# A graph layer's edge loop on one core: gathers written out, a large load issued earlier, selections moved ahead of the last filter

## The chip, the cores and the metric

The kernel runs on one core of one Trainium2 chip. The metric is the device time of one execution in microseconds (us). The core has five engines that run side by side and wait for each other through semaphores: TensorE (PE, with its weight loads as PEld), VectorE (DVE), ScalarE (ACT), GpSimd (POOL) and SyncE (SP), whose work here is issuing DMAs. All DMAs, whoever issues them, are moved by 16 DMA engines.

## The reference, cut to what matters

```
h1  = x @ aw_W + aw_b                                  # 3125 nodes, 256 features
C   = 0.5 * (cos(edge_weight * pi / 10) + 1)           # 53125 edges, sorted by dst
Wf  = ssp(ssp(edge_attr @ m1_W + m1_b) @ m2_W + m2_b) * C[:, None]
msg = h1[src] * Wf
agg = segment_sum(msg, dst)
out = ssp(agg @ o1_W + o1_b) @ o2_W + o2_b
y   = layernorm(x + out)                               # ssp(v) = softplus(v) - log 2
```

Everything is float32. The edges are padded to 53248.

## The kernel before

Nodes are cut into 25 tiles of 128 (`NTILES`), edges into 416 tiles of 128. Four edge tiles are a group, so there are 104 groups (`NG`), numbered 0 to 103. The order on every engine is written out by hand; nothing is scheduled.

**Node features.** PE computes h1 in 13 units (`UNITS`) of two node tiles each (line 508) into PSUM banks 4 to 7; DVE adds the bias and copies to SBUF (line 774); SP stores each unit to a DRAM table (line 275). After unit 7 (`H1_BEFORE_M1` is 8) PE computes the first filter layer of groups 0 and 1 (`m1`, line 524), then the other five units. Then it writes zeros to banks 4 to 7 with four matmuls (line 644, signal `banks_open`), after which ACT lays the bias of the second layer there (`lay_bias`, line 395).

**The edge loop.** A group's work is spread over several steps. In step s, PE runs `m2(s)` (line 539, 64 short matmul instructions), `m1(s+2)` (line 524), `sum_tiles(s-2)` (line 559: messages times selection) and `place_tiles(s-3)` (line 572). ACT runs exp and ln of the second layer of group s-1 (lines 389, 402), exp and ln of the first layer of group s+1 (lines 377, 382) and `lay_bias(s+1)`. DVE runs `copy_tiles(s-3)` (line 832), the three small instructions that make group s-1's selection (`match_own`, `place_own`, `weigh_own`: lines 811, 818, 823), `add_own(s-4)` (line 805), `filt(s-1)` (line 787), `act1(s+1)` (line 764) and `message(s-1)` (line 795: filter times gathered rows, both in SBUF). Steps 4 to 99 are hardware loops of four steps on PE, ACT and DVE.

**Gathers.** POOL issues four indirect DMAs for a group (line 340), each fetching 128 rows of 1 KB from the table into one of four message buffers. It may start group g when group g-4 has been summed (`msg_read`), and group 0 when the whole table is stored. Since the loop runs with a changing group number, the indices of 16 tiles at a time are first copied to `idx_now` (line 323).

**SP's queue.** After the table's 13 stores SP loads the edge attributes, 256 KB for two groups at a time (`attributes`, line 280), each after the `m1` that frees its buffer. Groups 4 and 5 are the first that are loaded so. After six such loads it loads o1_W, o2_W and then x (line 289, 3200 KB in one DMA).

**The end.** After the gathers POOL adds o2_b to x (line 358, 25 instructions). For the last group filter and message are made in halves (`last_messages`). PE runs 12 matmuls on zeros (line 550) before the last sum. Then seven chunks of nodes go through `o1` (line 666), exp, clamp, ln and max on ACT and DVE, `o2` (line 678) and the layer norm.

Of the kernel before, what the change touches and what calls it, by code (L numbers as in the profile page):

```python
# [31 lines left out]
I32 = mybir.dt.int32  # L32
F32R = mybir.dt.float32r
ALU = mybir.AluOpType
# [22 lines left out]
def gnn_resnorm_kernel(nc, x, xT, attrT, src, dst, dst_groups, edge_weight,  # L57
# [12 lines left out]
    H1_BEFORE_M1 = UNITS - 5  # L70
    CHUNKS = (NTILES + TILES - 1) // TILES
    assert KF == 2 and NG % UNROLL == 0 and N + WIN <= NP + WIN and NWIN * WIN == NP

    with ExitStack() as ctx:
# [63 lines left out]
        idx_now = sb("idx_now", [P, 2, UNROLL * TILES], I32)  # L138
# [14 lines left out]
        half_one = sb("half_one", [P, 1])  # L153

# [38 lines left out]
        idx_ready = sem("idx_ready")  # L193
# [42 lines left out]

        def count(g, half):
            return g + 1 + (half or 0)
# [8 lines left out]
        def _(sp):  # L247
# [24 lines left out]
            for u in range(UNITS):  # L272
# [3 lines left out]
                             h1_sb[:, 2 * u:2 * u + n, :]).then_inc(h1_stored, 16)  # L276
            def attributes(q, k):
# [11 lines left out]
            sp.dma_start(z[:, :, :], x.rearrange("(t p) f -> p t f", p=P)).then_inc(x_loaded, 16)  # L289
# [19 lines left out]
        def _(pool):  # L309
# [9 lines left out]
            BLOCK = UNROLL * TILES  # L319

            def copy_indices(n, c):

                pool.tensor_copy(idx_now[:, c, :], src_sb[:, bass.ds(n * BLOCK, BLOCK)]).then_inc(idx_ready, 1)

            def gather(g, k, n, last=False):

                if k % UNROLL == 0:
                    pool.wait_ge(idx_ready, n + 1)
                if k % UNROLL == 2 and not last:
                    for i in range(UNROLL):  # L330
                        if positive(n):
                            pool.wait_ge(gathered[i], n * (16 * TILES))
                    copy_indices(n + 1, 1 - k // UNROLL)
                read = g - 3 if isinstance(g, int) else nc.snap(g - 3)
                pool.wait_ge(h1_stored, 16 * UNITS)
                if positive(read):
                    pool.wait_ge(msg_read, read)
                for j in range(TILES):
                    i = k % UNROLL * TILES + j
                    pool.indirect_dma_start(msg[:, k % UNROLL, j * F:(j + 1) * F], None, h1_table,  # L340
                                            bass.IndirectOffsetOnAxis(idx_now[:, k // UNROLL, i:i + 1], 0))\
                        .then_inc(gathered[k % UNROLL], 16)

# [3 lines left out]
            for k in range(turn):  # L347
                gather(k, k, k // UNROLL)
# [703 lines left out]
```

## Time and profile before

| what | us |
|---|---|
| median of 3 runs (662.32 to 663.09) | 662.42 |
| the profiled execution | 662.57 |
| its span | 660.6 |
| PE busy | 630.4 (95%) |
| ACT busy | 561.1 (85%) |
| DVE busy | 547.6 (83%) |
| POOL busy | 455.2 (69%) |

The profiled execution is 0.15 us above the median; 1.97 us of it lie outside the span. The span falls into three stretches: about 38 us of loads and node features, the edge loop up to about 600 us, and the output stage. A busy PE is not a PE at its peak, since the ends of matmuls are modelled; what counts is who waits for whom.

### The profile page before, as it was taken

What the parts mean: (1) busy time and instruction counts of PE and PEld (TensorE: products, weight loads), DVE (VectorE), ACT (ScalarE), POOL (GpSimd) and SP (SyncE); (2) the same over time, 40 slices, a digit from 0 to 9 for tenths busy, and PEclk for the clock granted to TensorE, in tenths of its full rate; (3) what the DMA queues carried; (4) which work ended last, traced back from release to release, by engine and by line L of the source; (5) the groups of instructions that cost most, each with busy time, mean ns of one, the idle gap of its engine ahead of it and who ended that gap; (6) DMA issues with size and microseconds to landing.
All of it is one profiled execution on the core that took longest, in us unless ns stands there. A gap on an engine that the chain in (4) does not pass through costs nothing. (4 is left out here: it accounts for less than half of the span.)

```text
span 660.6 us, 25789 instructions
## 1 busy us (share of the span) xinstructions
PE 630.4 (95%) x10266; PEld 385.2 (58%) x10268; DVE 547.6 (83%) x991; ACT 561.1 (85%) x587; POOL 455.2 (69%) x476
## 2 busy tenths in 40 slices
PE   6989999999999999999999999999999999987992
PEld 5856655556555555555555555555555555553671
DVE  3548897998888888888888888888888888874785
ACT  3169998999999999999999999999999999961564
POOL 3057777777777777777777777777777777789000
PEclk9999999999999999999999999999999999996997
DMA  8644468343434344443434344343434444330022
GB/s 260 243 117 125 136 194 277 112 133 115 131 113 133 114 131 129 115 131 114 132 113 133 115 129 130 114 133 113 133 112 134 114 129 130 101 93 1 25 84 90
DMA packets 40765, 83.91 MB, mean 127 GB/s; under 512 B 8228, under 2 KB 19647, under 8 KB 40743
## 3 DMA queue, kind: packets, MB, share of 16 engines
q0 software_dynamic: 19968, 54.55, 27.7%
q1 hardware_dynamic: 20775, 29.07, 14.3%
q8 instruction: 13, 0.21, 0.1%
q14 instruction: 9, 0.07, 0.0%
HBM read 77.11 MB, written 6.48 MB: 127 GB/s over the span
## 5 line engine op out<-in xcount | busy, mean ns | idle before, releaser
L340 POOL DMA_INDIRECT msg<-h_table,idx_now x416 | 424.3, 1020 | 153.1 <-issue 115.9
L539 PE MATMUL psum<-m_sb,a 128*32 128x256 f32 x6656 | 378.3, 379 | 1.2 <-ACT psum L395 1.2
L539 PEld LDWEIGHTS psum<-m_sb,a 128*32 128x32 f32 x6656 | 210.8, 110 | 125.3 <-issue 2.0
L787 DVE SCALAR_TENSOR_TENSOR e<-e,psum 128x1024 f32<-128x1024 f32 (+1 forms) x105 | 127.1, 1211 | 31.6 <-ACT e L402 31.6
L395 ACT ACTIVATE psum<-m_bias 128x1024 f32<-128x1024 f32 x104 | 106.8, 1028 | 36.4 <-DVE e L787 27.3
L764 DVE SCALAR_TENSOR_TENSOR a<-e,psum 128x1024 f32<-128x1024 f32 x104 | 126.2, 1213 | 5.3 <-ACT e L382 5.3
L795 DVE TENSOR_TENSOR msg<-e,msg 128x1024 f32<-128x1024 f32 (+1 forms) x105 | 127.5, 1215 | 3.5 <-DMA msg<-h_table,idx_now 3.1
L402 ACT ACTIVATE e<-e,half_one 128x1024 f32<-128x1024 f32 (+1 forms) x105 | 119.0, 1134 | 0.0
L382 ACT ACTIVATE e<-e,half_one 128x1024 f32<-128x1024 f32 x104 | 118.7, 1142 | 0.1
L524 PE MATMUL psum<-att,m_sb 64*128 64x256 f32 x832 | 117.7, 402 | 0.0
L377 ACT ACTIVATE e<-psum 128x1024 f32<-128x1024 f32 x104 | 106.4, 1023 | 11.6 <-PE psum L524 11.5
L389 ACT ACTIVATE e<-psum 128x1024 f32<-128x1024 f32 (+1 forms) x105 | 105.7, 1007 | 2.8 <-PE psum L539 2.8
L524 PEld LDWEIGHTS psum<-att,m_sb 64*128 64x128 f32 x832 | 71.7, 186 | 47.0 <-issue 42.4
L559 PE MATMUL psum<-msg,own_sel 128*32 128x256 f32 x832 | 66.9, 393 | 6.2 <-DVE msg L795 3.9
L832 DVE COPY tiles_sb<-psum 128x256 f32<-128x256 f32 x104 | 44.1, 424 | 28.2 <-PE psum L559 27.9
L572 PEld LDWEIGHTS psum<-place,tiles_sb 128*32 128x32 f32 x1664 | 39.1, 111 | 18.2 <-issue 1.0
L572 PE MATMUL psum<-place,tiles_sb 128*32 128x64 f32 x1664 | 42.9, 221 | 0.2 <-issue 0.2
L559 PEld LDWEIGHTS psum<-msg,own_sel 128*32 128x32 f32 x832 | 16.6, 108 | 40.7 <-issue 32.7
L508 PE MATMUL psum<-aw_sb,xT_sb 128*128 128x256 f32 x100 | 25.4, 416 | 6.5 <-DMA xT_sb<-in_xT 6.1
L811 DVE TENSOR_TENSOR own_sel<-iota,rel 128x128 f32<-128x128 f32 x104 | 29.8, 287 | 1.9 <-issue 1.9
L823 DVE TENSOR_TENSOR own_sel<-own_sel,cut 128x128 f32<-128x128 f32 x104 | 30.4, 292 | 0.0
L805 DVE TENSOR_TENSOR agg<-agg,psum 128x128 f32 x104 | 29.4, 283 | 0.6 <-PE psum L572 0.5
(72 smaller groups left out, 258.9 us busy)
## 6 DMA issues: line engine op xcount, KB each, us to landing
att<-in_attrT SPq DMA_DIRECT2D x52, 256.0 KB, 2.8
msg<-h_table,idx_now POOLq DMA_INDIRECT x416
z<-in_x SPq DMA_DIRECT2D x1, 3200.0 KB
h_table<-h_sb SPq DMA_DIRECT2D x12, 256.0 KB, 2.7
out<-z SPq DMA_DIRECT2D x5, 512.0 KB
xT_sb<-in_xT SPq DMA_DIRECT2D x1, 1152.0 KB, 10.4
xT_sb<-in_xT SPq DMA_DIRECT2D x2, 512.0 KB, 6.4
xT_sb<-in_xT SPq DMA_DIRECT2D x1, 1024.0 KB, 8.0
```

Of the source, the lines that this page charges most:

```text
L340: pool.indirect_dma_start(msg[:, k % UNROLL, j * F:(j + 1) * F], None, h1_table, bass.IndirectOffsetOnAxis(idx_now[:, k // UNROLL, i:i + 1 ...
L377: nc.scalar.activation(e1[:, b, :], u1[b], ACT.Exp).then_inc(exp1_done, 1)
L382: nc.scalar.activation(e1[:, b, :], e1[:, b, :], ACT.Ln, bias=half_one[:, 0:1]).then_inc(ln1_done, 1)
L389: nc.scalar.activation(part(e2[:, b, :], half), u2_part(b, half), ACT.Exp).then_inc(exp2_done, 1)
L395: nc.scalar.activation(u2[k % 2].rearrange("p a (t f) -> p (a t) f", f=F), m2_bias[:, :].unsqueeze(1).to_broadcast([P, TILES, F]), ACT.Copy)\
L402: nc.scalar.activation(part(e2[:, b, :], half), part(e2[:, b, :], half), ACT.Ln, bias=half_one[:, 0:1])\
L524: last = nc.tensor.matmul(u1[b][:, eh, h * HE:(h + 1) * HE], m1_sb[rows, h * P:(h + 1) * P], att[rows, k // 2, k % 2 * HE:(k % 2 + 1) * HE ...
L539: last = nc.tensor.matmul(u2[b][c:c + TWIN, h, j * F:(j + 1) * F], a1[:, b, e0 + c:e0 + c + TWIN], m2_sb[:, kf, :], start=False, stop=(kf ...
L559: last = nc.tensor.matmul(tile_sum[(k + 1) % 2][j * TWIN:(j + 1) * TWIN, :], own_sel[:, k, j, :], msg[:, k, j * F:(j + 1) * F], start=True ...
L764: nc.vector.scalar_tensor_tensor(out=a1[:, b, :].rearrange("p (h e) -> p h e", h=KF), in0=e1[:, b, :].rearrange("p (h e) -> p h e", h=KF), ...
L787: nc.vector.scalar_tensor_tensor(out=e, in0=e, scalar=LN_MAX, in1=u2_part(b, half), op0=ALU.min, op1=ALU.max).then_inc(wf_ready, 1)
L795: nc.vector.tensor_tensor(rows, part(e2[:, k % 2, :], half), rows, ALU.mult).then_inc(msg_ready, 1)
```

## The change

1. **POOL.** The loop over gathers and the copies to `idx_now` are gone: all 416 indirect DMAs are written out and read their indices straight from `src_sb`.
2. **x plus bias.** The 25 additions leave POOL. DVE makes one of them (`residual`) at the end of each pass of its four-step loop, and the last one after the loop. x is therefore loaded earlier: SP issues it directly behind the table's stores, ahead of the attribute loads.
3. **First bias.** Units 8 to 12 of the node features use banks 6 and 7 alone. PE opens banks 4 and 5 after unit 7, and 6 and 7 after `m2(0)`; ACT lays the bias of group 0 between. `act1(0)` is done after unit 9 and not after unit 11.
4. **Last selections.** The three instructions for group 103 move from `last_messages` to the end of step 103, and the four register loads of window starts are spread over steps 100 to 103.
5. **Forms.** `place_own` is a tensor_tensor and no longer a tensor_scalar, and `copy_tiles` adds a column of zeros and is no longer a copy.

```diff
@@ SP
+            sp.dma_start(z[:, :, :], x.rearrange("(t p) f -> p t f", p=P)).then_inc(x_loaded, 16)
+
             def attributes(q, k):
...
             sp.dma_start(o2_sb[:, :, :], o2_W.rearrange("(k p) f -> p k f", p=P)).then_inc(o_loaded, 16)
-            sp.dma_start(z[:, :, :], x.rearrange("(t p) f -> p t f", p=P)).then_inc(x_loaded, 16)
@@ POOL
+            pool.wait_ge(h1_stored, 16 * UNITS)
+            for g in range(NG):
+                if g >= 4:
+                    pool.wait_ge(msg_read, g - 3)
                 for j in range(TILES):
...
+                    t = g * TILES + j
+                    pool.indirect_dma_start(msg[:, g % 4, j * F:(j + 1) * F], None, h1_table,
+                                            bass.IndirectOffsetOnAxis(src_sb[:, t:t + 1], 0))\
+                        .then_inc(gathered[g % 4], 16)
@@ ACT
+                if edge and s == 0:
+                    act.wait_ge(banks_open, 2)
...
             lay_bias(0, 0)
-            lay_bias(1, 1)
@@ PE
+                    pe.wait_ge(h1_ready, u - 3 if u < H1_BEFORE_M1 else u - 1)
+                bank = psum[:, h1_bank(u), :]
...
+                if edge and s == 0:
+                    pe.wait_ge(h1_ready, UNITS)
+                    open_banks(1)
...
+            pe.wait_ge(h1_ready, H1_BEFORE_M1 - 2)
+            open_banks(0)
@@ DVE
+            def residual(t):
+
+                dve.wait_ge(x_loaded, 16)
+                nc.vector.tensor_tensor(z[:, bass.ds(t, 1), :], z[:, bass.ds(t, 1), :], o2_bias[:, :].unsqueeze(1),
+                                        ALU.add).then_inc(xb_ready, 1)
...
+                tail = fits and edge and s >= NG - UNROLL
+                ahead = [dve.value_load(base_i[0:1, s:s + 1], min_val=0, max_val=N)] if tail else []
...
+                if fits and edge and s == NG - 1:
+                    match_own(s, k)
+                    place_own(s, k)
+                    weigh_own(s, k)
```

On SP, in the program behind the table's stores (h_table is the table in DRAM, att the attributes, z the tile that x is loaded into), before:

```order
L275 DMA h_table<-h_sb 128x2x256 x12
L275 DMA h_table<-h_sb 128x256
L280 DMA att<-in_attrT 128x512 x6
L287 DMA o_sb<-in_o_W 128x2x256
L288 DMA o_sb<-in_o_W 128x2x256
L289 DMA z<-in_x 128x25x256
```

and now:

```order
L278 DMA h_table<-h_sb 128x2x256 x12
L278 DMA h_table<-h_sb 128x256
L280 DMA z<-in_x 128x25x256
L285 DMA att<-in_attrT 128x512 x6
L292 DMA o_sb<-in_o_W 128x2x256
L293 DMA o_sb<-in_o_W 128x2x256
```

The load of x has moved ahead of six attribute loads.

On DVE, from the last whole filter of the program (that of group 102) to the filter halves of group 103, before:

```order
L787 SCALAR_TENSOR_TENSOR e<-e,psum 128x1024
L795 TENSOR_TENSOR msg<-e,msg 128x1024
L832 COPY tiles_sb<-psum 128x256
L890 TENSOR_LOAD base_i
...
L890 ISA x2
L811 TENSOR_TENSOR own_sel<-iota,rel 128x128
L818 TENSOR_SCALAR place<-iota,tile_off 128x64
L823 TENSOR_TENSOR own_sel<-own_sel,cut 128x128
L805 ISA
L805 TENSOR_TENSOR agg<-agg,psum 128x2x64
L787 SCALAR_TENSOR_TENSOR e<-e,psum 128x512
```

and now:

```order
L767 SCALAR_TENSOR_TENSOR e<-e,psum 128x1024
L868 TENSOR_LOAD base_i
L868 ISA x2
L775 TENSOR_TENSOR msg<-e,msg 128x1024
L791 TENSOR_TENSOR own_sel<-iota,rel 128x128
L798 TENSOR_TENSOR place<-iota,tile_off 128x64
L803 TENSOR_TENSOR own_sel<-own_sel,cut 128x128
L812 TENSOR_TENSOR tiles_sb<-psum,zero 128x256
L785 ISA
L785 TENSOR_TENSOR agg<-agg,psum 128x2x64
L767 SCALAR_TENSOR_TENSOR e<-e,psum 128x512
```

Four register loads in a row are gone from there (one stands ahead of the message, the others in the steps before), and the selections come ahead of the copy, which waits for PE.

On PE, from the node features to the first steps of the loop, before:

```order
L524 MATMUL psum<-att,m1_sb 128x256 x8
L508 MATMUL psum<-aw_sb,xT_sb 128x256 x18
L644 MATMUL psum<-zeros_bf 128x512 x4
L647 TENSOR_LOAD widest_i
L647 ISA x2
L691 COMPARE_AND_BRANCH
L539 MATMUL psum<-m2_sb,a1 32x256 x32
L524 MATMUL psum<-att,m1_sb 128x256 x4
```

and now:

```order
L488 MATMUL psum<-zeros_bf 128x512 x2
L504 MATMUL psum<-att,m1_sb 128x256 x8
L481 MATMUL psum<-aw_sb,xT_sb 128x256 x18
L626 TENSOR_LOAD widest_i
L626 ISA x2
L670 COMPARE_AND_BRANCH
L519 MATMUL psum<-m2_sb,a1 32x256 x32
L488 MATMUL psum<-zeros_bf 128x512 x2
```

Two of the four matmuls on zeros stand ahead of the first filter layer, the other two behind `m2(0)`.

## Rows read from the trace of the kernel before

**Rows 1.** Windows view: stretch, length, busy us (instructions) per engine, granted clock, DMA share, GB/s
```profile
250.00:350.00 100.00, 100.00 (x1820) 59.44 (x1820) 89.22 (x152) 95.27 (x95) 77.85 (x81) 1.00 0.43 125
```

**Rows 2.** Timeline, PE's first filter layer: start, us, engine, line, operation [idle before, releaser]
```profile
105.13 1.13 PE L524 MATMUL psum<-att,m_sb 64*128 64x256 f32 x8
...
111.55 1.14 PE L524 MATMUL psum<-att,m_sb 64*128 64x256 f32 x8
...
116.86 1.14 PE L524 MATMUL psum<-att,m_sb 64*128 64x256 f32 x8
...
578.84 1.14 PE L524 MATMUL psum<-att,m_sb 64*128 64x256 f32 x8
```

**Rows 3.** Timeline inside one step of the loop: POOL's gathers and DVE
```profile
302.60 0.95 POOL L340 DMA_INDIRECT msg<-h_table,idx_now  x1 [0.30 <-issue]
...
302.95 1.22 DVE L795 TENSOR_TENSOR msg<-e,msg 128x1024 f32<-128x1024 f32 x1
...
303.85 1.14 POOL L340 DMA_INDIRECT msg<-h_table,idx_now  x1 [0.30 <-issue]
...
305.99 1.22 DVE L787 SCALAR_TENSOR_TENSOR e<-e,psum 128x1024 f32<-128x1024 f32 x1 [0.27 <-ACT e L402]
```

**Rows 4.** Timeline around the start of the loop
```profile
26.83 8.04 PE L508 MATMUL psum<-aw_sb,xT_sb 128*128 128x256 f32 x36
...
36.60 54.05 SPq L280 DMA_DIRECT2D att<-in_attrT  x6
37.40 1.97 ACT L395 ACTIVATE psum<-m_bias 128x1024 f32<-128x1024 f32 x2 [9.11 <-PE psum L644]
...
38.57 3.66 PE L539 MATMUL psum<-m_sb,a 128*32 128x256 f32 x64 [1.21 <-ACT psum L395]
38.79 1.14 POOL L340 DMA_INDIRECT msg<-h_table,idx_now  x1 [30.20 <-DMA h_table<-h_sb]
...
51.47 1.14 PE L524 MATMUL psum<-att,m_sb 64*128 64x256 f32 x8
...
57.12 1.14 PE L524 MATMUL psum<-att,m_sb 64*128 64x256 f32 x8
```

**Rows 5.** DMA view: issues by tile, with KB each and us from issue to landing
```profile
att<-in_attrT SPq DMA_DIRECT2D x52, 256.0 KB, 2.8
...
o_bias<-in_o_b SPq DMA_DIRECT2D x1, 1.0 KB, 7.1
```

**Rows 6.** The load of x: timeline rows, and the windows view of the microsecond in which it ends
```profile
91.69 0.47 SPq L289 DMA_DIRECT2D z<-in_x  x1
...
102.50 1.23 DVE L795 TENSOR_TENSOR msg<-e,msg 128x1024 f32<-128x1024 f32 x1 [2.42 <-DMA msg<-h_table,idx_now]
...
109.00:110.00 1.00, 1.00 (x28) 0.59 (x20) 0.54 (x3) 1.00 (x3) 0.69 (x2) 1.00 0.69 236
```

**Rows 7.** Timeline from the last gathers to the output stage
```profile
585.24 1.19 POOL L340 DMA_INDIRECT msg<-h_table,idx_now  x1 [0.30 <-issue]
...
588.56 1.23 DVE L795 TENSOR_TENSOR msg<-e,msg 128x1024 f32<-128x1024 f32 x1 [0.72 <-DMA msg<-h_table,idx_now]
...
590.91 0.94 POOL L340 DMA_INDIRECT msg<-h_table,idx_now  x1 [0.30 <-issue]
...
592.02 0.80 DVE L811 TENSOR_TENSOR own_sel<-iota,rel 128x128 f32<-128x128 f32 x1 [1.90 <-issue]
...
597.33 1.08 PE L559 MATMUL psum<-msg,own_sel 128*32 128x256 f32 x8 [3.93 <-DVE msg L795]
...
600.24 9.02 PE L666 MATMUL psum<-agg,o_sb 128*128 128x384 f32 x16 [0.59 <-DVE agg L805]
...
605.80 1.05 ACT L449 ACTIVATE e<-psum,o_bias 128x384 f32<-128x384 f32 x2 [14.88 <-PE psum L666]
```

**Rows 8.** Windows view at the end of the loop: the granted clock stands third from the right
```profile
595.00:596.00 1.00, 0.00 (x0) 0.00 (x0) 1.00 (x2) 0.00 (x0) 1.00 (x1) 0.80 0.00 0
...
605.00:606.00 1.00, 1.00 (x3) 0.52 (x2) 0.00 (x0) 0.20 (x1) 1.00 (x3) 0.58 0.00 0
```

More of the change, by code:

```diff
@@ L153, in gnn_resnorm_kernel @@
         half_one = sb("half_one", [P, 1])
+        zero = sb("zero", [P, 1])
         dst_loaded = sem("dst_loaded")
@@ L317, in _ @@
             pool.wait_ge(edge_loaded, 48)
[L319 to L337, printed above, removed]
-                for j in range(TILES):
[L339 to L342, printed above, removed]
@@ L344, in _ @@
-            turn = 2 * UNROLL
-            assert NG % turn == 0
-            copy_indices(0, 0)
-            for k in range(turn):
-                gather(k, k, k // UNROLL)
-            with pool.Fori(1, NG // turn - 1) as q:
-                for k in range(turn):
-                    gather(q * turn + k, k, q * 2 + k // UNROLL)
-            for k in range(turn):
-                gather(NG - turn + k, k, NG // UNROLL - 2 + k // UNROLL, last=(k >= UNROLL))
-            pool.wait_ge(x_loaded, 16)
@@ L510, in h1, with open_banks @@
                 last.then_inc(h1_done, 1)
+            def open_banks(b):
+                for h in range(2):
+                    last = nc.tensor.matmul(u2[b][:, h, :], zeros_bf[:, 0:P], zeros_bf[:, :], start=True, stop=False,
+                                            skip_group_check=True)
+                last.then_inc(banks_open, 1)
             def m1(g, k, c, fits=True):
@@ L640, in _ @@
             pe.wait_ge(m2_loaded, 16)
-            pe.wait_ge(h1_ready, UNITS)
-            for b in range(2):
-                for h in range(2):
-                    last = nc.tensor.matmul(u2[b][:, h, :], zeros_bf[:, 0:P], zeros_bf[:, :], start=True, stop=False,
-                                            skip_group_check=True)
-            last.then_inc(banks_open, 1)
             widest_span = pe.value_load(widest_i[0:1, 0:1], min_val=0, max_val=2 * NP)
@@ L921, in edges @@
                         step(q * UNROLL + k, k, fits, q)
+                    residual(q - 1)
+                residual(NTILES - 1)
+                starts = []
                 for s in range(NG - UNROLL, NG):
-                    step(s, s % UNROLL, fits, s // UNROLL)
-                last_messages(fits)
+                    starts += step(s, s % UNROLL, fits, s // UNROLL)
+                last_messages(fits, starts)
             steps = [0]
```

38 lines of the change are left out of this document (14 added, 24 removed).

## The prediction

> **What bounds the kernel now.** I read the windows view first. In the middle of the loop PE is busy 100 of 100 us, ACT 95.3, DVE 89.2, POOL 77.9 [rows 1]. The timeline confirms PE: from 116.86 to 578.84 its first filter layer starts 88 times, 87 steps of 5.310 us [rows 2]. DVE waits 0.27 us for ACT ahead of its filter in each step [rows 3], so the loop has slack everywhere but on PE. What the change does to DVE or POOL in the middle is worth nothing unless it passes that slack. What can move the time stands at the ends: the start, where PE waits for the bias [rows 4]; the stall from the load of x, a step of 6.42 us in place of 5.31 [rows 2]; and the tail, where PE waits 3.93 us for the last messages and ACT 14.88 us for the first output matmuls [rows 7].
>
> The sum is made against the profiled execution, 662.57 us (span 660.6 and 1.97 outside it), 0.15 over the median of 662.42; I carry differences over unchanged.
>
> **Gathers written out, no index copies.** POOL's gathers last 0.95 us and start 0.30 after the one before, so four need 5.0 us of a 5.31 us step. The fourth lasts 1.14: it starts 0.90 us into DVE's message product and ends 0.83 us after it [rows 3]. The products so hold POOL at four gathers per step, and will go on doing so. The copies cost POOL time that it would wait away: 0 us. Written-out code as such: 0 as well, since the gathers of the first groups, where the present code is written out too, already ran the same 0.95.
>
> **x plus bias on DVE.** 25 additions of 128x256. The nearest is half a message half, about a third of the 1.22 us product, so 0.4 us once per four steps, against a slack on DVE of 0.27 us ahead of the filter and some more ahead of the copy. Hidden: 0, at worst 25 x 0.15 = 4 us. The two changed forms read as many elements as before: 0, either way by a few hundredths per step under the same cover.
>
> **x loaded ahead of the attributes.** This is the term I expect to hurt. Before, x was issued at 91.69 and its traffic ended at about 109.5, in the microsecond whose rate is down to 236 GB/s [rows 6]: 17.8 us. Behind it nothing urgent was queued. Now the attributes of groups 4 and 5 are queued behind it, and PE wants them at 51.47 or a little before [rows 4]. Do they wait for all of x? The row nearest to it says so: the 1 KB bias, issued behind other loads on SP's queue, took 7.1 us to land, while a 256 KB attribute load alone takes 2.8 [rows 5]. SP issued the first attributes at 36.60 [rows 4]; x takes that place, so it ends at 36.6 + 17.8 = 54.4, and the attributes land at about 55.1. The bounds are 52.5 (x meets no gathers until 38.8 and runs faster) and 57.
>
> PE then has nothing to do from about 51 to 55.1. In the tail an idle PE that stopped at 593.4 was granted half the clock (1.2 GHz) from 595.6 on (0.80 in that microsecond), and got 2.4 GHz back at about 605.8 (0.58), 5.6 us after its matmuls of 600.24 began [rows 7, 8]. I assume the same here: 5.6 us at half speed, 2.8 us lost. `m1(5)` starts at 55.1 + 5.1 (a step without its placing) + 2.8 = 63.0 instead of 57.12 [rows 4]: 5.9 us late. PE is the bound from there, so the delay stays. 0.1 us comes back, as the next step was 0.1 above the later pitch. And the old stall at 106 (6.42 - 5.31 = 1.1) goes [rows 2]. **Start and loop: +4.7 us**, from +1 (52.5 and no loss of clock) to +6.6 (57).
>
> **First bias amid the node features.** PE ends the features at 34.87 and starts `m2(0)` at 38.57, held by the bias, for which ACT had waited on PE [rows 4]. Up to 3.7 us are on offer to `m2(0)`, about 1 to `m1(2)`'s successors, since the second opening now stands behind `m2(0)`. All of it comes before 51, ahead of the wait for the attributes, and disappears in it: 0. If that wait is not there, it is worth about 1.
>
> **The tail.** Before, DVE finished message 102 at 589.8, spent 1.90 us on four register loads, and the selections lasted up to 0.80 each beside POOL's additions [rows 7]. Now loads and selections come earlier; only copy, add and the halves are left. Filter 103 can begin at about 590.5; two halves of filter and message at half of 1.22 each (0.65) end at 593.1. The matmuls on zeros end at 593.4, so the last sum starts there and not at 597.33: -3.9. PE has hardly paused, so it keeps 2.4 GHz; the 2.9 us from that sum to 600.24 become 2.0: -0.9. The first output matmuls, 5.56 us long (600.24 to 605.80) at half clock, take 2.8: -2.8. Without POOL's additions DVE's first clamp is shorter: -0.4. **Tail: -8.0 us.** Behind that the output stage is PE's and unchanged.
>
> This holds only if the last gather lands by 591.2. Before, it ended at 591.85; a gather that ended at 586.43 was waited for until 588.56, so landing takes 2.1 and the last landed at about 594.0 [rows 7]. The stall at the start helps: DVE stands still for some 5 us while POOL goes on, which gives POOL two or more gathers of 1.25 us lead, and nothing takes them back. So 594.0 - 2.5 = 591.5: just in time.
>
> Sum: +4.7 - 8.0 = -3.3; 662.57 - 3.3 = 659.3, and against the median 659.1.
>
> **The rivals.**
>
> *B. The attributes do not wait for x.* Then only gathers are late, as at 102.50, where a message waited 2.42 us [rows 6]. The early bias gives 1 back, the old stall of 1.1 goes: +0.3. With the tail, 662.42 + 0.3 - 8.0 = 654.7. For it: no row shows an attribute load behind x. The Trainium skill ("DMA: Bandwidth & Descriptors", Queues, rings and completion order) states that each DMA engine takes one queue's descriptors in ring order and alternates between queues; by that rule the attributes, on SP's queue like x, wait (659.1), and without it the sum is 654.7.
>
> *C. The last gather is late again.* The stall comes, but POOL gains no lead. The last messages end near 596, PE idles over 2 us and loses its clock again: the tail gives -1.8. 662.42 + 4.7 - 1.8 = 665.3, slower. It decides where the last gather lands after about 593.
>
> *D. The added instructions cost POOL a gather.* A gather that starts in a DVE instruction with two SBUF inputs waits for its end [rows 3], and `residual` is such an instruction, right behind the product. The third gather after a product starts about 0.35 us ahead of the next; if `residual` (0.4) pushes it over, POOL loses one gather of 1.25 us in each of 24 passes. After its lead is spent that is up to 24 x 1.1 = 26 us: about 680. Against it: the gather that waits at the product may be let in ahead of `residual`. The Trainium skill ("SBUF — State Buffer", Who interferes with whom) states that a VectorE instruction with two SBUF inputs contends with a GpSimd instruction that reads SBUF, which speaks against this change; the 1.14 us row agrees.
>
> **How the numbers follow.** The forecast, A: 0.47, between 656.5 and 661.5 by its bounds. B: 0.22, 653.5 to 656. C: 0.13, 662.5 to 666. D: 0.06. A longer wait for x, or a slack on DVE that is passed, 661 to 664: 0.12. The range 653.5 to 663.5 leaves out D and most of C. A difference of 0.2% (1.3 us) is about what a measurement of this kernel can tell from none. Faster (below 661.1): nearly all of A, and B: 0.68. Same: 0.14. Slower: 0.18.
>
> **What would show it.** In the changed kernel's trace PE should be idle ahead of the `m1` of group 4 until about 55, at half clock for some us behind, and `m1(5)` should start near 63. From there steps of 5.31, with no 6.4 near 106. Gathers: one in four longer, as before. At the end no register loads ahead of the last filter, the wait of 3.93 us nearly gone, the clock at full through the first output matmuls. Wrong would be: `m1(4)` at 50 (B), messages that wait for gathers in the loop (D), a last message that waits for its gather (C), or steps longer than 5.31 with DVE never waiting.

## The result, and the profile after

| what | us |
|---|---|
| before, median of 4 runs (661.77 to 663.09) | 662.37 |
| after, median of 4 runs (657.44 to 657.91) | 657.55 |
| ratio, 95% interval | 0.9928 (0.991 to 0.9945) |
| forecast | 659.1 (653.5 to 663.5) |
| profiled execution of after, and its span | 657.91, 656.1 |

The change is worth 0.7%. The forecast was 1.55 us too high, with the sign and the range right. Both of its terms turned out smaller than worked out, and both mainly for the same reason: the time at which a DMA lands. All executions of this study are fast ones but one of adds_on_pool, which the ratio of that kernel leaves out.

The middle of the loop is as before. Windows view of the changed kernel, same stretch and columns as [rows 1], and two starts of PE's first filter layer where the stall of 6.42 us stood ([rows 2]):

```profile
250.00:350.00 100.00, 100.00 (x1816) 59.48 (x1812) 91.08 (x157) 95.25 (x95) 77.14 (x76) 1.00 0.42 123
```
```profile
107.90 1.14 PE L504 MATMUL psum<-att,m_sb 64*128 64x256 f32 x8
...
113.21 1.14 PE L504 MATMUL psum<-att,m_sb 64*128 64x256 f32 x8
```

PE is full, its step is 5.31 us. DVE is 1.9 us busier in 100 us, by `residual`, and nobody waits for it. Timeline inside a step that ends a pass, to be held against [rows 3]:

```profile
312.99 1.22 DVE L767 SCALAR_TENSOR_TENSOR e<-e,psum 128x1024 f32<-128x1024 f32 x1 [0.27 <-ACT e L374]
...
315.26 1.22 DVE L775 TENSOR_TENSOR msg<-e,msg 128x1024 f32<-128x1024 f32 x1
...
316.15 1.15 POOL L329 DMA_INDIRECT msg<-h_table,src_sb  x1 [0.30 <-issue]
...
316.40 0.42 DVE L824 TENSOR_TENSOR z<-z,o_bias 128x256 f32 x1
```

The gather that the product holds ends at 317.30, 0.82 us behind the product, although `residual` already runs. The addition takes 0.42 us (forecast 0.4) and does not hold the gather longer.

The start, to be held against [rows 4] (timeline), then the load of x in the page's DMA section, then the windows view (the granted clock stands third from the right):

```profile
34.55 3.66 PE L519 MATMUL psum<-m_sb,a 128*32 128x256 f32 x64
...
35.48 0.46 SPq L280 DMA_DIRECT2D z<-in_x  x1
...
48.69 1.23 DVE L775 TENSOR_TENSOR msg<-e,msg 128x1024 f32<-128x1024 f32 x1 [3.61 <-DMA msg<-h_table,src_sb]
...
52.00 2.08 PE L504 MATMUL psum<-att,m_sb 64*128 64x256 f32 x8 [3.17 <-DMA att<-in_attrT]
...
54.85 5.28 PE L519 MATMUL psum<-m_sb,a 128*32 128x256 f32 x64
...
60.06 1.14 PE L504 MATMUL psum<-att,m_sb 64*128 64x256 f32 x8
```
```profile
z<-in_x SPq DMA_DIRECT2D x1, 3200.0 KB, 15.4
```
```profile
50.00:51.00 1.00, 0.00 (x0) 0.00 (x0) 1.00 (x4) 0.00 (x0) 0.74 (x1) 1.00 1.07 371
...
51.00:52.00 1.00, 0.00 (x1) 0.01 (x1) 1.00 (x2) 0.38 (x1) 0.94 (x1) 0.68 0.79 254
...
52.00:53.00 1.00, 1.00 (x4) 0.84 (x6) 0.72 (x1) 1.00 (x2) 0.71 (x1) 0.50 0.49 131
...
58.00:59.00 1.00, 1.00 (x24) 0.52 (x20) 1.00 (x2) 0.49 (x1) 0.85 (x1) 0.91 0.38 94
```

`m2(0)` starts 4 us earlier (34.55 for 38.57), and `m1(4)` waits 3.17 us for attributes behind x: `m1(5)` comes at 60.06 and not at 57.12. PE stands still, and its clock is halved (0.50, 1.2 GHz) until 58.1. The last `m1` is at 580.53, 1.7 us later than before.

The tail, to be held against [rows 7], and the clock at its end ([rows 8]):

```profile
589.59 1.23 DVE L775 TENSOR_TENSOR msg<-e,msg 128x1024 f32<-128x1024 f32 x1
...
589.66 1.98 POOL L329 DMA_INDIRECT msg<-h_table,src_sb  x1 [0.30 <-issue]
...
594.29 0.69 DVE L775 TENSOR_TENSOR msg<-e,msg 128x512 f32<-128x512 f32 x1 [1.57 <-DMA msg<-h_table,src_sb]
...
595.68 0.69 DVE L775 TENSOR_TENSOR msg<-e,msg 128x512 f32<-128x512 f32 x1
...
596.43 0.64 PE L539 MATMUL psum<-msg,own_sel 128*32 128x256 f32 x8 [1.50 <-DVE msg L775]
...
598.68 5.82 PE L645 MATMUL psum<-agg,o_sb 128*128 128x384 f32 x15 [0.59 <-DVE agg L785]
...
601.60 1.05 ACT L422 ACTIVATE e<-psum,o_bias 128x384 f32<-128x384 f32 x2 [8.99 <-PE psum L645]
...
602.68 0.56 DVE L929 TENSOR_SCALAR e<-e 128x768 f32<-128x768 f32 x1 [4.15 <-ACT e L422]
```
```profile
594.00:595.00 1.00, 0.92 (x5) 0.20 (x2) 0.71 (x2) 0.00 (x0) 0.00 (x0) 1.00 0.00 0
...
600.00:606.00 6.00, 5.49 (x16) 2.60 (x15) 1.70 (x3) 3.02 (x5) 0.00 (x0) 1.00 0.00 0
```

The register loads are gone from there and DVE has the filter half ready at 592.7, but it waits for the last gather. PE's pause ahead of the last sum is 1.50 us in place of 3.93, and the clock stays at full (2.4 GHz).

**How to split a time.** The span of each profile is split here into four numbers: the start of the last `m1`; from there to the last sum of messages, `S`; from the sum to ACT's first exp of the output stage, `E`; and the rest, which is nearly the same in all profiles, 54.4 to 54.9. Before: 578.84 + 18.49 + 8.47 + 54.8 = 660.6. After: 580.53 + 15.90 + 5.17 + 54.5 = 656.1. So the start lost 1.7, the tail gained 2.6 (the sum) + 3.3 (the clock) + 0.3 (the clamp, 0.56 us).

### The profile page after: what moved, and what is told of

Its sections match the earlier page's. It is cut to its first block, busy times and chain, and to the rows that moved or that the text cites. A ratio compares the mean times of both kernels' runs of the same rounds, so it can differ in the third digit from the quotient of the medians.

```text
span 656.1 us, 25463 instructions
## 1 busy us (share of the span) xinstructions
PE 629.2 (96%) x10268; PEld 384.4 (59%) x10268; DVE 554.6 (85%) x1017; ACT 562.2 (86%) x587; POOL 433.4 (66%) x425
## 4 chain that ended last, share of the span: by engine, by line
POOL 65%; issue 20%; PE 8%; DVE 2%; DMA 2%; ACT 1%; SPq 1%; POOLq 0%; DVEq 0%; ACTq 0%
POOL msg L329 65%; PE psum L481 3%; PE psum L645 3%; PE psum L657 2%; DMA xT_sb<-in_xT 1%; DMA msg<-h_table,src_sb 1%; DVE a L937 1%; DVE stats L952 0%; ACT z L444 0%; ACT e L422 0%; DVE z L947 0%; DMA h_table<-h_sb 0%; ACT e L431 0%; PE psum L504 0%; DVE msg L775 0%
## 5 line engine op out<-in xcount | busy, mean ns | idle before, releaser
L329 POOL DMA_INDIRECT msg<-h_table,src_sb x416 | 427.0, 1027 | 157.4 <-issue 126.5
L812 DVE TENSOR_TENSOR tiles_sb<-psum,zero 128x256 f32<-128x256 f32 x104 | 44.2, 425 | 26.7 <-PE psum L539 26.7
## 6 DMA issues: line engine op xcount, KB each, us to landing
z<-in_x SPq DMA_DIRECT2D x1, 3200.0 KB, 15.4
```

Source lines behind the costliest of these rows:

```text
L329: pool.indirect_dma_start(msg[:, g % 4, j * F:(j + 1) * F], None, h1_table, bass.IndirectOffsetOnAxis(src_sb[:, t:t + 1], 0))\
```

## The experiments

All kernels are the changed kernel with the edit shown, but for one. Experiments 1 to 4, 5 and 6 are three groups. They ran on different chips, each beside runs of the kernel before (medians 661.78, 662.54 and 662.50). The pair of the result is a fourth comparison (before 662.37). So times are compared only within a group, and a comparison across groups goes by the ratio to before and is weaker. The ratio in the table is the recorded one and not the quotient of the two medians. The columns: "pause" is PE's wait ahead of the last sum; "lead" is the number of gathers that POOL has started by the end of the product of message g, less 4g, in the middle of the loop (counted in the timeline at g = 50).

| kernel | median us (runs) | ratio to before, 95% | m1(5) | last m1 | lead | S | pause | E | span |
|---|---|---|---|---|---|---|---|---|---|
| before | | | 57.12 | 578.84 | 8 | 18.49 | 3.93 | 8.47 | 660.6 |
| after | 657.55 (4) | 0.9928 (0.991 to 0.9945) | 60.06 | 580.53 | 10 | 15.90 | 1.50 | 5.17 | 656.1 |
| attributes_first | 657.96 (4) | 0.99 (0.9841 to 0.9959) | 56.35 | 577.41 | 9 | 17.26 | 2.71 | 7.45 | 656.6 |
| keep_clock | 661.75 (10) | 0.9975 (0.9949 to 1.0002) | 56.93 | 579.52 | 8 | 17.50 | 2.76 | 7.79 | 659.3 |
| late_selections | 661.14 (10) | 0.9975 (0.995 to 1.0) | 59.07 | 579.56 | 9 | 17.39 | 3.04 | 7.94 | 659.4 |
| before_x_early | 661.76 (10) | 0.9989 (0.996 to 1.0018) | 57.83 | 578.26 | 9 | 18.18 | 3.84 | 8.47 | 659.7 |
| gathers_in_loop | 657.50 (9) | 0.9909 (0.9878 to 0.994) | 59.66 | 580.15 | 9 | 17.13 | 2.64 | 6.69 | 658.4 |
| adds_on_pool | 660.54 (9) | 0.9954 (0.9901 to 1.0006) | 59.08 | 579.54 | 8 | 19.23 | 3.24 | 7.76 | 661.4 |
| late_bias | 658.29 (9) | 0.993 (0.9905 to 0.9954) | 58.48 | 578.94 | 9 | 17.15 | 2.66 | 7.73 | 658.3 |
| old_forms | 658.28 (9) | 0.9924 (0.9898 to 0.995) | 58.70 | 579.17 | 9 | 16.44 | 1.93 | 5.17 | 655.3 |
| changed_again | 658.70 (12) | 0.9939 (0.9914 to 0.9963) | 59.78 | 580.31 | 10 | 16.16 | 1.76 | 5.17 | 656.1 |
| halves | 656.76 (9) | 0.9902 (0.987 to 0.9934) | 58.55 | 578.99 | 9 | 15.71 | 1.06 | 5.17 | 654.4 |
| first_halves | 655.35 (6) | 0.9896 (0.9856 to 0.9936) | 56.73 | 577.62 | 9 | 15.75 | 1.26 | 5.16 | 653.0 |
| pieces_halves | 656.41 (7) | 0.9905 (0.9871 to 0.9939) | 55.35 | 579.11 | 10 | 14.45 | none | 5.17 | 653.2 |

The columns from "m1(5)" on come from one execution of each kernel, and executions of one kernel differ by more than most of the effects sought here: those of changed_again last 656.80 to 660.46 us. Three profiles are of long executions: attributes_first (658.47, the longest of four that go down to 655.06), gathers_in_loop (660.25, where six of nine lie between 656.30 and 657.91) and late_bias (660.23, the longest of nine). What they show of the tail need not hold for most executions of these kernels.

**1. attributes_first.** Do the attributes really wait for x, and is that what costs?

```diff
-            sp.dma_start(z[:, :, :], x.rearrange("(t p) f -> p t f", p=P)).then_inc(x_loaded, 16)
...
                     attributes(q, k)
+                    if q == 1 and k == 0:
+                        sp.dma_start(z[:, :, :], x.rearrange("(t p) f -> p t f", p=P)).then_inc(x_loaded, 16)
```

> The changed kernel with one order turned round: SP issues the attributes of groups 4 and 5 first, and x directly behind them. Theory 1 (the attributes wait in SP's queue behind x): PE's first filter layer of group 4 no longer waits 3.17 us, starts near 49 and not at 52.0, the clock stays at 1.00, and that of group 5 starts near 56.5 and not at 60.06, 3.5 us earlier, which lasts to the end of the loop. But POOL has less time ahead, so the last gather may land later against the last message; the tail gives back 1 to 3.5 us. Sum: 654.0 to 657.5. Theory 2 (x holds up only gathers, and the wait for attributes is due to the total traffic): group 4 starts at 51 or later, time as the changed kernel, 657.5.

Timeline at the start and in the tail:

```profile
48.20 1.23 DVE L776 TENSOR_TENSOR msg<-e,msg 128x1024 f32<-128x1024 f32 x1 [3.35 <-DMA msg<-h_table,src_sb]
...
48.51 1.13 PE L505 MATMUL psum<-att,m_sb 64*128 64x256 f32 x8
...
52.33 0.64 PE L540 MATMUL psum<-msg,own_sel 128*32 128x256 f32 x8 [2.68 <-issue]
```
```profile
588.83 0.95 POOL L330 DMA_INDIRECT msg<-h_table,src_sb  x1 [0.30 <-issue]
...
592.54 0.69 DVE L776 TENSOR_TENSOR msg<-e,msg 128x512 f32<-128x512 f32 x1 [2.94 <-DMA msg<-h_table,src_sb]
...
594.67 1.08 PE L540 MATMUL psum<-msg,own_sel 128*32 128x256 f32 x8 [2.71 <-DVE msg L776]
```

One place in SP's queue decides: with 256 KB ahead of x, `m1(4)` starts at 48.51 with no wait; with it behind x, at 52.00. That settles rival B's question. x still costs something: message 0 waits 3.35 us for its gathers, and PE then stands for 2.68 us ahead of its sum, so `m1(5)` follows 7.84 us after `m1(4)`. The last `m1` is 3.1 us earlier than in the changed kernel. The profiled execution gains nothing by it (span 656.6 for 656.1), and the median of 657.96 lies just above the expected 654.0 to 657.5: the last message now waits 2.94 us for its gather, PE pauses 2.71 us, the clock is halved in the tail (1.08 us for the sum in place of 0.64), and S and E together are 3.6 us longer. In this execution the tail takes what the start gains. That it does so in every one is not shown: the runs reach down to 655.06, and the ratio, 0.99, has an interval (0.9841 to 0.9959) that covers both no gain over the changed kernel and a gain of several us.

**2. keep_clock.** How much of the late `m1(5)` is the clock? PE gets 15 matmuls on zeros to do while it waits for the attributes.

```diff
+                if edge and s == 2:
+                    for _ in range(15):
+                        nc.tensor.matmul(u1[0][:, 0, :], zeros_bf[:, 0:P], zeros_bf[:, :], start=True, stop=True,
+                                         skip_group_check=True)
```

> The changed kernel with 15 matmuls of zeros on PE ahead of the first filter layer of group 4, about 3.2 us of work where PE waits for the attributes. This separates the wait from the loss of clock that follows it. Theory 1 (the clock falls because PE stood still): the granted clock stays at 1.00 from 51 to 59, group 5's first filter layer starts near 57.9 and not at 60.06, 2.2 us earlier, and the kernel gains 1 to 2.2 us: 655.3 to 656.5. Theory 2 (the half clock costs nothing, ACT and DVE would have held PE anyway): the same 657.5, with PE waiting for the first filter of group 3 or for the bias in place of running slowly.

`m1(4)` at 51.84, `m1(5)` at 56.93, a step of 5.09 in place of 8.06: the half clock cost 3.0 us in the profile of after. In the end the kernel gains nothing over the one before (661.75) and is behind the changed one, where 655.3 to 656.5 was expected. Two things eat the 3.0 us and more. One is the tail, as in experiment 1. The other is odd: one step in each pass of four is 5.40 us and not 5.31, its `m2` being longer. Timeline in the middle:

```profile
309.37 3.64 PE L519 MATMUL psum<-m_sb,a 128*32 128x256 f32 x64
...
312.94 1.14 PE L504 MATMUL psum<-att,m_sb 64*128 64x256 f32 x8
...
314.68 3.73 PE L519 MATMUL psum<-m_sb,a 128*32 128x256 f32 x64
...
318.34 1.14 PE L504 MATMUL psum<-att,m_sb 64*128 64x256 f32 x8
```

24 passes of 0.09 make 2.2 us, and the last `m1` comes only 1.0 us earlier than in the changed kernel. The loop's instructions are the same; they only stand further on in PE's program. Whether it is their place that makes the one `m2` longer was not tried.

**3. late_selections.** The register loads and the three selection instructions go back behind message 102.

```diff
-                if fits and edge and s == NG - 1:
-                    match_own(s, k)
-                    place_own(s, k)
-                    weigh_own(s, k)
...
+                starts = [dve.value_load(base_i[0:1, n:n + 1], min_val=0, max_val=N) if fits else None
+                          for n in range(g - 3, g + 1)]
+                if fits:
+                    match_own(g, k)
+                    place_own(g, k)
+                    weigh_own(g, k)
```

> The changed kernel with the four register loads and the three selection instructions of group 103 back behind the message of group 102, as before. Theory 1 (they were on the path of the tail): DVE idles 1.9 us ahead of the selections, the last message ends near 597.1 and not 596.4, since the first half no longer waits 1.57 us for its gather but for the selections: +0.7 us if PE keeps its clock (658.2), +3.7 us if PE's pause of some 2.2 us costs it the clock as before (661.2). I take the second. Theory 2 (the tail's gain comes from POOL's additions being gone): at most +0.7.

661.14, a ratio of 0.9975 where the changed kernel has 0.9928 on another chip: by these two about 3 us are lost, two thirds of the gain. All ten runs lie at 659.36 or above. DVE spends 2.07 us on the loads, PE pauses 3.04 us and the clock goes (windows view):

```profile
598.00:599.00 1.00, 0.58 (x16) 0.37 (x16) 0.37 (x3) 0.00 (x0) 0.00 (x0) 0.66 0.00 0
...
600.00:601.00 1.00, 1.00 (x3) 0.59 (x2) 0.00 (x0) 0.00 (x0) 0.00 (x0) 0.50 0.00 0
```

The first half of the last message still waits 0.64 us for its gather, so even here the gather, and not the selections, is what it waits for last. S, too, puts the price of the selections by themselves low: 17.39 here, 16.44 to 17.15 in the three other kernels of the same lead whose end is as in the changed kernel (gathers_in_loop, late_bias, old_forms). That is 0.2 to 1.0 us; the rest is E, 7.94 against 5.17, in the profiles whose pause is short enough. The profiles of gathers_in_loop and late_bias lose the clock without this edit, so that the move decides over the clock rests on the runs and is not shown by the traces.

**4. before_x_early.** The kernel before, with the load of x moved ahead of the attributes and nothing else.

```diff
+            sp.dma_start(z[:, :, :], x.rearrange("(t p) f -> p t f", p=P)).then_inc(x_loaded, 16)
...
-            sp.dma_start(z[:, :, :], x.rearrange("(t p) f -> p t f", p=P)).then_inc(x_loaded, 16)
```

> The kernel before with one line moved: x is loaded directly behind the table's stores, ahead of the attributes of group 4. Its additions stay on POOL, behind the gathers. Theory 1: PE waits for the attributes of group 4 until about 53 and loses its clock; the first filter layer of group 5 starts near 61.0 and not at 57.12 (+3.9); the step of 6.42 near 106 is gone (-1.1); the message of group 102 no longer waits 0.72 us for its gather. Net +2.1: 664.5. Theory 2 (the early load is free): -1.1 or -1.8, 660.6 to 661.3.

`m1(4)` waits 1.70 us, and the clock stays at 1.00. `m1(5)` is 0.7 late, the stall of 6.42 is gone, the last `m1` is 0.6 earlier: the term that the forecast had at +4.7 is about nothing here. The time is unchanged (664.5 expected).

**5. gathers_in_loop, late_bias, old_forms, adds_on_pool.** Each part that was forecast at nothing, undone alone. In their order: the copies of indices and POOL's loop of 8 groups; the bias opened and laid after all features; the two instruction forms; the 25 additions on POOL after the gathers.

```diff
+            def copy_indices(n, c):
+
+                pool.tensor_copy(idx_now[:, c, :], src_sb[:, bass.ds(n * BLOCK, BLOCK)]).then_inc(idx_ready, 1)
```
```diff
-            pe.wait_ge(h1_ready, H1_BEFORE_M1 - 2)
-            open_banks(0)
...
+            pe.wait_ge(h1_ready, UNITS)
+            open_banks(0)
+            open_banks(1)
```
```diff
-                nc.vector.tensor_tensor(place[:, k, :], iota[:, :], tile_off[:, bass.ds(g, 1)].to_broadcast([P, WIN]),
+                nc.vector.tensor_scalar(place[:, k, :], iota[:, :], tile_off[:, bass.ds(g, 1)], None,
...
+                nc.vector.tensor_copy(tiles_sb[:, b, :], tile_sum[(k + 1) % 2]).then_inc(tiles_copied, 1)
```
```diff
+            for t in range(NTILES):
+                last = pool.tensor_tensor(z[:, t, :], z[:, t, :], o2_bias[:, :], ALU.add)
+            last.then_inc(xb_ready, 1)
...
-                    residual(q - 1)
```

> The changed kernel with POOL's gathers back in their loop and their indices copied 16 tiles at a time, all else as changed. Theory 1 (DVE's message product holds POOL at four gathers per step in either form): the last gather ends within 0.5 us of the 591.6 it had, the loop's steps stay 5.31, and the time is within 1 us of 657.5. Theory 2 (the written-out gathers are what made the kernel faster): POOL falls behind by the copies, 26 x 0.1 to 0.2 us, the last gather ends 2.5 us or more later, and the kernel gets 2.5 to 5 us slower, 660 to 662.5.

> The changed kernel with the first bias laid as before, both banks behind the node features. Theory 1 (what the early bias gains is swallowed by the wait for the attributes): the second filter layer of group 0 starts near 38.5 and not at 34.55, but the first filter layer of group 4 at 52 to 53 as now, since only x's issue moves, by up to 0.9 us; +0 to +1.0 us: 657.5 to 658.5. Theory 2 (the early start is kept): the first filter layer of group 5 starts 3 us later and the kernel is 3 us slower, 660.5.

> The changed kernel with place_own as a tensor_scalar and copy_tiles as a copy again. Theory 1: the tensor_scalar lasts 0.25 us instead of 0.22, and up to 0.39 where it meets a gather, under DVE's slack of 0.27 us and more per step; steps stay at 5.31; within 0.5 us of 657.5. Theory 2 (these forms hold up POOL or DVE): the gathers beside them get longer, one in four by 0.1 to 0.2 us, and the last gather ends 1 us or more later: +1 to +4 us.

> The changed kernel with x plus bias back on POOL behind the gathers, x still loaded early. Theory 1: the 25 additions in DVE's loop were hidden, so the steps stay at 5.31 and the last first-filter layer starts at 580.5 as before; in the tail the message halves last 0.9 to 1.1 us and not 0.69, the first clamp 0.93 and not 0.56: +0.7 to +1.1 us, and up to +3.5 if PE's pause then costs it the clock. 658.3 to 661. Theory 2 (the additions on DVE cost the loop time): the last first-filter layer starts 1 us or more earlier, and the sum is 0 or a gain.

The first three lie within 0.8 us of each other (657.50, 658.29, 658.28), with intervals that cover one another: copies, forms and the early bias are worth nothing that these runs show. One detail was expected otherwise: the last gather of gathers_in_loop ends at 592.52, 0.9 us behind that of the changed kernel and not within 0.5. For the bias the two traces offer a reason. With it late, SP issues x at 36.98 and not at 35.48, and PE reaches its wait later too:

```profile
36.98 0.43 SPq L280 DMA_DIRECT2D z<-in_x  x1
...
53.39 1.13 PE L503 MATMUL psum<-att,m_sb 64*128 64x256 f32 x8 [1.46 <-DMA att<-in_attrT]
```

PE waits 1.46 us, keeps its clock through the start, and is at `m1(5)` 1.6 us before the changed kernel. The early bias brings x forward by 1.5 us and then loses that in a pause (3.17 us) that cost the clock.

adds_on_pool has the largest S of all. Its timeline in the tail:

```profile
592.56 0.95 POOL L329 DMA_INDIRECT msg<-h_table,src_sb  x1 [0.30 <-issue]
...
593.53 12.59 POOL L336 TENSOR_TENSOR z<-z,o_bias 128x256 f32<-128x256 f32 x17
...
596.18 0.72 DVE L781 TENSOR_TENSOR msg<-e,msg 128x512 f32<-128x512 f32 x1 [3.08 <-DMA msg<-h_table,src_sb]
...
597.61 1.11 DVE L781 TENSOR_TENSOR msg<-e,msg 128x512 f32<-128x512 f32 x1
```

Beside POOL's additions the second half takes 1.11 us (0.69 without), and the last gather ends 1.9 us later than in after (593.51 for 591.64). The additions explain the 0.4 us; why the lead was 8 in this execution stays open. Its runs spread from 657.62 to 667.91, so its median (2.2 us above the next of its group) is not firm, and the interval of its ratio covers both no gain over the kernel before and the gain of the changed one.

**6. changed_again, halves, first_halves, pieces_halves.** The profiles so far gave a theory: the time at the end is set by when the last gather lands, and by whether PE's pause there costs the clock. POOL is held to four gathers per step by the products, so it wins lead only while DVE stands still, at the start; a good start gives a late gather. Then the cure lies in the tail: let the first half of the last message wait for its own two gathers.

```diff
-                        .then_inc(gathered[g % 4], 16)
+                        .then_inc(first_half if g == NG - 1 and j < 2 else gathered[g % 4], 16)
...
-                dve.wait_ge(gathered[k], rounds * (16 * TILES) + 16 * TILES)
+                if half is None:
+                    dve.wait_ge(gathered[k], rounds * (16 * TILES) + 16 * TILES)
+                elif half == 0:
+                    dve.wait_ge(first_half, 32)
+                else:
+                    dve.wait_ge(gathered[k], rounds * (16 * TILES) + 32)
```

first_halves has the edit of attributes_first besides. pieces_halves has this one, and `residual` waits for all three pieces:

```diff
+                    i = (q - 1) * 2 + k
+                    if i < 3:
+                        a, b = (0, 8, 16, NTILES)[i:i + 2]
+                        sp.dma_start(z[:, a:b, :], x[a * P:b * P, :].rearrange("(t p) f -> p t f", p=P))\
+                          .then_inc(x_loaded, 16)
```

> The changed kernel once more, unaltered, beside the three kernels of this batch. In the seven kernels run so far whose start is nearly the same, the half clock behind the wait for the attributes lasted about 3 us and the step behind it 6.5 to 6.8 us, where the profiled execution of the changed kernel shows 6.5 us of half clock and a step of 8.06; and POOL's lead over the products was 9 gathers in most, 10 in that execution. Theory: the two go together, a longer standstill at the start buys POOL a gather of lead and the tail gives it back, so the time does not care: 657.5, with the last first filter layer either near 579.3 and the first bias of the output stage some 24.5 us behind it, or at 580.5 and 21.1 behind it. Rival: that execution was a late one at the start and a good one in the tail by chance of each, and a second profile shows other pairs, such as 579.3 with 21.1 (span 654.9) or 580.5 with 25 (span 660).

> The changed kernel with one edit: the first half of the last message waits for the two gathers of its own half, not for all four. In the changed kernel VectorE was ready for that half at 592.72 and waited 1.57 us for the fourth gather, which landed at 594.24. Theory (the last gather holds the tail): the first half starts at about 592.7, the second one waits until 594.25 at most, the last sum starts at 595.0 in place of 596.43: -1.4 us against the changed kernel, 656.1; in an execution whose fourth gather lands a gather later the second half waits for it and PE's pause falls from 2.6 to about 2.4 less the work saved, which may keep the clock and so bring up to 3 us more. Rival: the gathers of one group land together, since they share the queue with the group before, so the first half waits just as long: 657.5. Second rival: VectorE is not what the last sum waits for, PE's own zeros are: then nothing as well.

> The changed kernel with two edits: x is loaded behind the attributes of groups 4 and 5, and the first half of the last message waits for its own two gathers. With the first edit alone (on record as attributes_first) the last first filter layer came 3.1 us earlier, but the last message waited 2.94 us for its fourth gather (landed 592.54), PE paused 2.71 us and took the output matmuls at half clock (7.86 us in place of 6.25), and the time was that of the changed kernel. Theory (the gain of the start is lost in the wait for the fourth gather and the clock that goes with it): the first half starts at 589.6, the second at 592.55, the last sum at 593.3 in place of 594.67 with a pause of about 1.3 us, the clock stays at full, and the first bias of the output stage starts near 598.1 in place of 602.12: about -4, 654.0. Rival (the clock goes by the pause of VectorE's and PE's whole tail, not by this one): only 1.4 us come, 656.5.

> The changed kernel with two edits: x is loaded in three pieces, each behind an attribute load of a later group, and the first half of the last message waits for its own two gathers. Theory: with at most 1 MB ahead of anything, neither the attributes of groups 4 and 5 nor the gathers of message 0 come late at the start (in attributes_first message 0 waited 3.35 us for them), so the first filter layer of group 5 starts at about 53.5 to 55 and the last one at 575 to 576.5. POOL then gains no lead over the products (8 gathers), its last gather lands about 15.1 us behind that, 590.5 to 591.6, and the last sum follows 0.8 us later; PE's pause is about 1.4 us and its clock stays. First bias of the output stage at 597 to 597.7 against 601.60: 653 to 653.6. Rival (the three pieces take the same bytes from the gathers, which only shifts the waits to the messages of groups 1 and 2): the start gives no more than first_halves, 654 to 656; or, if the pause exceeds 2.5 us, the clock is lost in the tail and it is 656 to 657.

changed_again shows the pair of the first profile again: step 4 to 5 of 7.87 us (8.06), lead 10 (10), 21.3 us from the last `m1` to the exp (21.1), span 656.1 (656.1). Five kernels with the same order at the start have a step of 6.5 to 6.8 and a lead of 9 or 8. So a longer standstill goes with a lead of a gather or two more, as the theory had it. That the time doesn't care was only half right: at lead 9 the spans of old_forms and gathers_in_loop are 655.3 and 658.4. Half of the 3.1 us between them is the clock of the tail (E of 5.17 and 6.69), the rest the last `m1` (1.0) and S (0.7).

halves, timeline of the tail:

```profile
590.40 0.94 POOL L330 DMA_INDIRECT msg<-h_table,src_sb  x1 [0.30 <-issue]
...
591.27 0.69 DVE L781 TENSOR_TENSOR msg<-e,msg 128x512 f32<-128x512 f32 x1
...
593.95 0.69 DVE L781 TENSOR_TENSOR msg<-e,msg 128x512 f32<-128x512 f32 x1 [1.39 <-DMA msg<-h_table,src_sb]
...
594.70 0.64 PE L540 MATMUL psum<-msg,own_sel 128*32 128x256 f32 x8 [1.06 <-DVE msg L781]
```

The last gather started as late as in late_bias (590.36), where the sum came at 596.09 with half clock behind it. Here the first half is out of the way, the sum comes at 594.70 and the clock stays. Median 656.76 against 658.70: -1.9 (expected -1.4, up to 3 more). The two rivals, landing together and PE's own zeros, fall.

first_halves, timeline of the tail:

```profile
589.03 0.95 POOL L331 DMA_INDIRECT msg<-h_table,src_sb  x1 [0.30 <-issue]
...
592.62 0.69 DVE L782 TENSOR_TENSOR msg<-e,msg 128x512 f32<-128x512 f32 x1 [1.42 <-DMA msg<-h_table,src_sb]
...
593.37 0.64 PE L541 MATMUL psum<-msg,own_sel 128*32 128x256 f32 x8 [1.26 <-DVE msg L782]
...
598.53 1.05 ACT L424 ACTIVATE e<-psum,o_bias 128x384 f32<-128x384 f32 x2 [8.85 <-PE psum L647]
```

The sum at 593.37 (expected 593.3) after a pause of 1.26 (1.3), the exp at 598.53 (598.1), span 653.0. It is the fastest of the study, 655.35, 3.35 us under changed_again on the same chip (654.0 expected, 656.5 by the rival). Against halves it is only 1.4 us, with runs that overlap (654.63 to 657.58 and 655.44 to 658.54). In the profiles the coupling is plain: both kernels with the attributes first have a last `m1` some 3 us earlier than the changed kernel, and only the one that waits in halves brings that to the first exp (598.53 against 602.12). The medians fit it, but attributes_first ran four times on another chip and its ratio can't be told from that of first_halves, so they don't prove it.

pieces_halves has the best tail (no pause, S 14.45) and misses the start:

```profile
44.94 1.22 DVE L785 TENSOR_TENSOR msg<-e,msg 128x1024 f32<-128x1024 f32 x1
...
53.65 1.23 DVE L785 TENSOR_TENSOR msg<-e,msg 128x1024 f32<-128x1024 f32 x1 [3.42 <-DMA msg<-h_table,src_sb]
...
55.35 1.13 PE L509 MATMUL psum<-att,m_sb 64*128 64x256 f32 x8 [0.93 <-DVE tiles_sb L822]
...
62.35 1.14 PE L509 MATMUL psum<-att,m_sb 64*128 64x256 f32 x8
```

Message 0 is no longer late, message 1 waits 3.42 us in its place, and the steps behind are 7.00, 5.75 and 6.46 us: the rival that the waits only shift. The last `m1` came at 579.11 and not at 575 to 576.5, POOL's lead is 10 and not the 8 expected, and the time is 656.41 and not 653 to 653.6. Cut in these places, the bytes of x cost the gathers no less than in one piece.

## Why the prediction was right, and where it was off

**What bounds the kernel.** Right. The steps are 5.31 us before and after, and all of the difference lies at the two ends.

**Copies, forms, x plus bias: 0.** Right. `residual` takes 0.42 us and hides; rival D fell, since the gather held by the product ends 0.82 us behind it with `residual` running, as it does without ([rows 3]), and POOL's lead is 10 at product 3 and still at product 70. Putting the additions back on POOL didn't gain, and may have lost. The argument on copies (POOL would wait that time away) stands: gathers_in_loop has the same step of 5.31 us and a median of 657.50.

**x ahead of the attributes: +4.7 forecast, +1.7 measured.** The mechanism was right: the 256 KB wait behind x 3.17 us in the changed kernel, ahead of it none in attributes_first. That agrees with the rule of ring order that the prediction took from the Trainium skill ("DMA: Bandwidth & Descriptors", Queues, rings and completion order). The step that was mis-sized is "36.6 + 17.8 = 54.4". Two numbers in it were those of the kernel before. SP issued x at 35.48, since the early bias also brings PE, DVE and so the last store forward. And x took 15.4 us, not 17.8: the 17.8 come from a place where gathers ran all along, while here POOL's first gather starts 2.7 us after x; whether that is all of the difference wasn't tried (and the 15.4 run to the landing, the 17.8 to the end of the traffic). `m1(4)` at 52.00 in place of 55.1 makes 3.1 us; the half clock cost 3.0 where I had 2.8. So `m1(4)` came even before the bound of 52.5 that I gave for just this case. The term's lower bound, +1, was also summed wrongly: `m1(5)` at 52.5 + 5.1 = 57.6 is 0.5 late, and less 0.1 and 1.1 that makes -0.7. before_x_early measured -0.6. Which part of the change is to thank shows in before_x_early and late_bias: with a pause of 1.5 to 1.7 us the clock stays, and `m1(5)` is 0.7 to 1.4 us late and not 2.9.

**First bias: 0.** Right in size, by another way. I had it vanish in the wait; by the traces of the changed kernel and late_bias it brings the load forward and then costs the clock.

**The tail: -8.0 forecast, -6.2 measured.** Clock and output matmuls -3.3 (I had -0.9 and -2.8), clamp -0.3 (-0.4), the last sum -2.6 from the last `m1` (-3.9). The step that was mis-sized is "594.0 - 2.5 = 591.5: just in time". POOL did win lead at the start, two gathers: the gather that the product of message m holds is now the second of group m+2, before it was the fourth of m+1. But the last gather started inside the product of message 102 and lasted 1.98 us until 591.64. Counted from the last `m1`, that is 1.9 us sooner than before (11.11 for 13.01) and not 2.5. And it landed 2.6 us later, at about 594.25, not 2.1. So part of rival C came true (1.57 us of wait), while its price, the clock, did not come due: a pause of 1.50 us kept it. C was near: in the profiles of gathers_in_loop, late_bias and attributes_first, all with the changed kernel's tail, the pause is 2.64 to 2.71 us and the clock falls. These are long executions of their kernels, so how often it falls is open.

**The sum.** Both misses, -3.0 at the start and +1.8 in the tail, have the opposite sign, so the total was off by less than either. That is partly luck and partly the coupling: what DVE stands still at the start, the last gather is early at the end. Two sums of the ranges don't follow from their terms: with the start between +1 and +6.6 the forecast lies between 655.4 and 661.0 and not 656.5 and 661.5, and D's 26 us on top of it make 685 and not 680. Neither touches the forecast itself.

## What to carry to other kernels

A load of 3 MB moved up in a queue costs whoever stands behind it in that queue (3.17 us of waiting here), and its duration has to be estimated for the place it moves to, not taken from the one it leaves (15.4 us for 17.8). Where one engine's pace is locked to another's, a gain at the start can return as a wait at the end; look at who is waited for last there before counting it. And a last piece of work that is done in halves should wait in halves: that alone was worth 1.9 us here, and in the profile of first_halves the gain at the start came through with it. Last, look at the spread of a kernel's executions before explaining it by the profile of one.

## What the runs showed of the hardware

- **Pause and clock.** In the tail, PE's pauses of 1.06, 1.26, 1.50, 1.76 and 1.93 us kept 2.4 GHz; those of 2.64, 2.66, 2.71, 2.76, 3.04, 3.24, 3.84 and 3.93 lost it. At the start, pauses of 1.46 and 1.70 kept it, and so did 2.68 (attributes_first) and 2.66 (first_halves); 2.99 to 3.33 lost it.
- **Length of the half clock.** After nearly the same pause at the start (2.99 to 3.33 us) it lasted about 3.4 us in five kernels (gathers_in_loop, late_selections, old_forms, adds_on_pool, halves) and about 6.8 us in both profiles of the changed kernel. The edits between them don't touch PE there; the cause is open.
- **A held gather.** In the middle of the loop a gather that starts inside the message product ends 0.81 to 0.83 us after the product, whether DVE goes on with `residual`, another instruction with two inputs in SBUF (317.30 in the changed kernel), or not [rows 3]. The one of 1.98 us in the tail fits this: it starts 0.07 us into the product and also ends 0.82 us after it.
- **Place in the program.** With 15 matmuls more ahead of the hardware loop one `m2` in each of its passes was 0.09 us longer (3.73 for 3.64, keep_clock). Only this one kernel shows it, and the cause is open.
